# A mixture-of-experts kernel: row scatters issued in pairs behind units of other work, and a clear behind each scatter

## What was changed

In the channel heads GpSimd clears a strip of 128 x 256 floats behind each scatter and waits for the clear before it goes on; nothing reads the strip. In the first and the second mixture GpSimd waits, ahead of every second scatter, until a further unit of the shared expert has been activated: from the 13th unit in the first mixture, from the 6th in the second. The third mixture's own scatters are as before.

```diff
@@ channel_heads
+            paused = sem("paused")
...
+            rest = carve([P, 256])
...
                 sent = itertools.product(range(LAST), range(4))
+                pause = Chain(pool, paused)
                 def send(b):
                     for t, i in itertools.islice(sent, scatter_in.get(b, 0)):
                         scatter(t, i)
+                        pause(nc.gpsimd.memset(rest, 0.0))
@@ mixture
+            send_from = {1: 13, 2: 6, 3: 0}[layer]
...
                     for i in range(k):
+                        if layer < 3 and i % 2 == 0:
+                            pool.wait_ge(sh_gated, send_from + ((t - t0) * k + i) // 2)
                         pool.indirect_dma_start(out=slots_in, in_=xn_wide[:, t, :], in_offset=None,
                                                 out_offset=bass.IndirectOffsetOnAxis(ap=row_in[:, t, i:i + 1], axis=0)
                                                 ).then_inc(scattered, 16)
```

## The program it belongs to

```python
# x, ctx: (16, 128, 256) float32
x = x + tanh(g_xattn[0]) * decay_summary(layernorm(x), ctx)
x = x + tanh(g_ffn[0])   * linear(layernorm(x))
x = x + tanh(g_xattn[1]) * masked_attention(layernorm(x), ctx)
x = x + tanh(g_ffn[1])   * moe(layernorm(x))       # 16 experts of 176, top 4, shared expert of 704
x = x + tanh(g_xattn[2]) * attention_32_heads(layernorm(x), ctx)
x = x + tanh(g_ffn[2])   * moe(layernorm(x))       # 16 experts of 128, top 2, two shared of 128
x = x + tanh(g_xattn[3]) * channel_heads(layernorm(x), ctx)   # 8 heads over channels
x = x + tanh(g_ffn[3])   * moe(layernorm(x))       # 16 experts of 128, top 4 in 2 of 4 groups, shared of 128
```

## Baseline

| | |
|---|---|
| time, median of 3 runs | 1408.84 us (1406.19 to 1413.4) |
| profiled execution: its time, its span | 1404.28 us, 1402.5 us |
| PE / PEld busy | 1099.4 us (78%) / 810.5 us (58%) |
| DVE / ACT / POOL busy | 753.7 us (54%) / 487.3 us (35%) / 608.1 us (43%) |
| granted TensorE clock, mean | 0.891 of full speed |
| scatters into the slots, POOL | 110 in the mixtures (106.3 us busy), 36 in the channel heads |

### Profiler output for the unedited kernel

The page is one execution under the profiler, slowest core; times in us unless marked ns, Lnnn a source line. Parts: engine busy times, 40 slices in busy tenths (PEclk is TensorE's granted clock), DMA queues, the critical chain, the costliest instruction groups (busy, mean ns, idle before and its releaser), DMA issues. The chain is left out here.

```text
span 1402.5 us, 25581 instructions
## 1 busy us (share of the span) xinstructions
PE 1099.4 (78%) x7222; PEld 810.5 (58%) x7223; DVE 753.7 (54%) x2787; ACT 487.3 (35%) x1309; POOL 608.1 (43%) x961
## 2 busy tenths in 40 slices
PE   4476984399999996799997789958987745699980
PEld 4354863187777774466665567844554424478760
DVE  6857432014444444687862455557777644455557
ACT  0054210011333332366653124424664521144430
POOL 5552046600333334565552405545554655145550
PEclk9988795699999998799996999977998966799995
DMA  9598942200333333211500114540003322156547
GB/s 408 160 308 261 340 148 89 93 0 16 104 106 106 106 109 107 75 48 60 219 25 32 70 42 139 148 157 2 2 2 125 129 78 82 58 134 164 155 124 301
DMA packets 92301, 169.45 MB, mean 121 GB/s; under 512 B 11102, under 2 KB 70750, under 8 KB 91230
## 3 DMA queue, kind: packets, MB, share of 16 engines
q1 hardware_dynamic: 72825, 114.71, 26.3%
q0 software_dynamic: 17664, 48.91, 9.6%
q10 hardware_dynamic: 1728, 4.79, 0.9%
HBM read 82.75 MB, written 85.61 MB: 120 GB/s over the span
## 5 line engine op out<-in xcount | busy, mean ns | idle before, releaser
L2236 PE MATMUL bank<-weights,xT 128*128 x832 | 241.6, 413 | 2.6 <-ACT xT L2330 2.4
L2059 POOL DMA_INDIRECT slots_out<-weights,y_rows x128 | 122.7, 959 | 164.3 <-DVE y_rows L2501 89.8
L2059 POOL DMA_INDIRECT slots_out<-pack,y_rows x80 | 76.7, 959 | 198.6 <-DVE y_rows L2501 190.0
L2236 PEld LDWEIGHTS bank<-weights,xT 128*128 128x128 f32 x832 | 142.4, 191 | 29.0 <-issue 5.1
L2053 POOL DMA_INDIRECT slots_in<-xn_wide,row_in x110 | 106.3, 966 | 120.3 <-DMA slots_in<-xs_wide 50.3
L2147 PE MATMUL bank<-xT,weights 128*128 128x256 f32 x416 | 113.2, 421 | 39.5 <-ACT xT L2294 36.8
L2147 PEld LDWEIGHTS bank<-xT,weights 128*128 128x128 f32 x416 | 85.7, 211 | 59.9 <-DVE rows L2432 30.1
L2330 ACT COPY xT<-bank 128x256 f32<-128x256 f32 x208 | 77.6, 373 | 117.3 <-PE bank L2228 109.8
L2432 DVE TENSOR_TENSOR rows<-rows,bank 128x256 f32<-128x256 f32 (+1 forms) x56 | 22.5, 402 | 155.8 <-ACT rows L2306 128.1
L1471 PE MATMUL bank<-ctx,weights 32*128 32x256 f32 x512 | 78.4, 451 | 35.3 <-DVE weights L1627 26.8
L1544 ACT ACTIVATE weights<-bank 128x512 f32<-128x512 f32 x128 | 72.8, 597 | 73.4 <-PE bank L1479 58.8
(11 more groups left out here) (432 smaller groups left out, 2467.5 us busy)
## 6 DMA issues: line engine op xcount, KB each, us to landing
slots_in<-xs_wide SPq DMA_DIRECT2D x16, 2112.0 KB, 18.9
weights<-slots_in SPq DMA_DIRECT2D x96, 132.0 KB
xs_wide<-slots_in SPq DMA_DIRECT2D x72, 132.0 KB
weights<-slots_out SPq DMA_DIRECT2D x17, 512.0 KB, 17.5
rows<-slots_out SPq DMA_DIRECT2D x16, 512.0 KB, 3.3
weights<-in_l_gu SPq DMA_DIRECT2D x1, 7040.0 KB
pack<-slots_in SPq DMA_DIRECT2D x40, 132.0 KB
weights<-in_l_gu SPq DMA_DIRECT2D x1, 4608.0 KB, 16.1
```

Of the source, the lines that this page charges most:

```text
L2059: pool.indirect_dma_start(out=slots_out, in_=y[:, n % U, :], in_offset=None, out_offset=bass.IndirectOffsetOnAxis(ap=y_rows[:, n % U:n % U ...
L2236: last = nc.tensor.matmul(out, xT[:, n.c % 2, c, :], flat(gu_w[:, ds(e, 1), c, :]), start=(c == 0), stop=(c == C - 1 and layer != 2))
```

## Measured

Run time went down by 5.5%.

The changed kernel takes 1329.07 us (median of ten runs, 1324.63 to 1336.06) against 1407.94 us; the ratio is 0.9446, 95% interval 0.9422 to 0.9469. It is 79 us faster; 33 were forecast. The profiled execution took 1337.45 us, 8 us above the median.

The account below looks back on a forecast made before the run. The shared expert's units, slowed by scatters, were taken to lie on the path, as the next stage waits for the last. Gains of 26 and 7 us, heads zero: 1408.8 − 33 = 1376 us, 8 in 10 between 1346 and 1402.

Parts of the forecast that it names:

- the shared expert was held up by the scatters: First mixture: engines run short of instructions or transfers during long scatter runs, losing 60 us on the path.
- a price per scatter remains, 0.53 us: First mixture: at most 0.53 us per scatter, taken from the channel heads; 34 of 60 us remain, 26 us gained.
- 7 were forecast for the second mixture: Second mixture, 18 scatters: a gain of 7 us, estimated by the same share as in the first mixture.
- the heads gain nothing: Channel heads: 36 clears lengthen GpSimd's work but thin the scatters out; the effect was set to zero.
- GpSimd pauses when units slow, and they recover: First two mixtures: a pair of scatters follows a unit, so slow units make GpSimd pause and then recover; no separate size.
- The rival, units that run only after their pair of scatters (1430 us): First mixture: each unit waits for its pair, 81 us lost instead of 60, about 1430 us; slower overall given 0.08.

## Looking back

### Why the prediction was wrong in size and right in direction

**The main cause.** Scatters issued back to back, one per 1.26 us, hold up TensorE and ScalarE: in the first mixture from some 15 us into a run until about 5 us after it. Scatters spaced to about 1.5 us on average hardly do. With nothing but a clear of 0.33 us and its wait of 0.28 us behind each scatter of the first two mixtures and of the channel heads, one scatter per 1.57 us, the kernel took 1320.0 us against 1404.3 us, and no unit of the first mixture was late; with the clear cut to 0.12 us, one scatter per 1.35 us, it took 1403.2 us against 1411.3 us. The change gains because both of its parts space the scatters out.

**That the shared expert was held up by the scatters: right.** The forecast read 60 us of loss from two copies 91 us apart where 31 were due. With clears in the scatters' place and the scatters behind the last unit, copies stood 15.46 us apart.

**That a price per scatter remains, 0.53 us: the step that failed.** The forecast took the difference between two batches of the channel heads, 13.06 us with six scatters against 9.88 without, as a price per scatter and carried it over to the 64 scatters of the first mixture, which left 34 of 60 us in place. There is no such fixed price: in the first mixture a scatter cost the units 0.94 us when it stood in a run of 32 (60 us for 64), about 0.2 us in the changed kernel (13 us for 64), and nothing at one per 1.57 us. So the first mixture gave 45 us instead of 26, and the stretch from there to the channel heads 9 more where 7 were forecast for the second mixture. Whether the price held for its own batch the traces do not settle: TensorE idled 1.5 us in it at a stretch with nothing to wait for, which was gone with the scatters spaced by clears, but then the batch took 11.97 us, all of it GpSimd's own work with the clears.

**That the heads gain nothing: wrong, too.** The forecast set them to zero, as the clears lengthen GpSimd's work and thin the scatters out. In the kernel before, their last 20 scatters were themselves runs, of 12 and 8, back to back, and TensorE's matmuls came singly within the first of them:

```profile
1131.86 0.29 PE L1401 MATMUL bank<-pack 128*128 128x80 f32 x1 [1.20 <-issue]
```

With the clears the stretch from the third mixture's weight load to its first tile load fell from 142.3 to 126.1 us; without them it was 148.6 us and the kernel took 1347.6 us instead of 1329.1.

**That GpSimd pauses when units slow, and they recover: seen, but not needed.** The trace of the changed kernel has such waits, of about 2 us, after as many as ten scatters back to back. With clears behind the scatters and no coupling to units the loss of the first mixture vanished entirely.

**The rival, units that run only after their pair of scatters (1430 us): did not occur.** It rightly saw that a pair of scatters, 2.53 us, nearly fills a unit of 2.59 us; but waits for units, of up to 2.6 us, broke the runs, the average spacing came out at 1.51 us, and that was enough.

**What stays open** is what in a scatter holds the other engines up. Rows of 64 instead of 1,056 bytes in the third mixture's 28 scatters, which the change left back to back, shortened that stretch only from 59.6 to 54.2 us and TensorE's idle time in it from 26.0 to 16.0, in one execution; so the bytes may have a share, and the rest is not explained.

### What to carry to other kernels

When TensorE's matmuls come singly with "issue" in front of them while GpSimd issues indirect DMAs back to back, suspect the DMAs' spacing before their bytes: put a waited instruction behind each, long enough to tell (here 0.33 us did it and 0.12 us did not), and see whether the other engines fill up. Price such a stall by an undisturbed stretch of the same work, and look for the same pattern in every stage that has a run of scatters, also in those where it looks harmless on average. Where 0.22 us of spacing decide between the whole loss and none, a price per item cannot be carried from one stage to another.

### What the runs showed of the hardware

- In the first mixture the step is sharp: TensorE was busy for 4.4 of 25 us at one scatter per 1.35 us and for 25.0 at one per 1.57 us, with a DMA share of 0.28 and 0.24.
- Both runs of 32 in the kernel before stall after about 15 us (from 187.8 to 203, from 234.4 to 250 us), which looks as if something were used up first; in the channel heads TensorE's first wait came sooner, 5 us into a run of six. The stall is no backlog of the scatters' bytes: the last DMA packet ended before 230 us and before 276 us, ScalarE and TensorE came back at 233 to 234 and at 280 us. The Trainium skill, page "Runtime: NRT & Kernel Launch", section "Instruction fetch mechanics", says that an engine's instructions come in blocks by a DMA queue of its own. The trace of the kernel before has two such queues, 84 packets in all, but records none between 200 and 282 us, the stretch with both stalls and both recoveries; that a late block is the cause is not shown.
- The granted clock of 203 to 228 us was 0.62 on average in the stall and 1.00 with spaced scatters; the first eight matmuls behind the stall took 3.78 us, at the lower of the two levels, against 1.89 to 1.99 us later. Of the first stall's loss some 2 us are this.
- The Trainium skill, page "SBUF — State Buffer", section "Who interferes with whom", says that only VectorE and GpSimd contend for SBUF, by a shared port, and that no DMA contends with a compute engine. The trace agrees as far as a running instruction goes: VectorE's products took 0.42 us inside the stall as outside. But TensorE and ScalarE nearly stood still between instructions while scatters ran (5.9 and 0.4 of 25 us busy), so overlapping the two was not free here.
